# The last attention block of a fused layer split into 384 queries and 128 dense ones

## What was changed

The last block is divided. Its first 384 queries (WIDTHS, SUBS) do the 64 rounds at 384 columns. The other 128 (LONE) then do 16 rounds of their own, each with 4 key tiles, so that a round again has 1024 columns a sigmoid; beside these rounds the 384 go through projection, norms, routing, ranks and scatter. Their tiles are 13. The 128 aren't scattered: all 8 experts and the shared one are applied to all of them, and VectorE adds each expert's output times its weight (comb, zero for those not chosen). The tail is units 0 to 13 of the 384, then units 0 to 8 of the 128; their expert weights are loaded from the end of the attention on. VectorE makes carried unit 14, then the projection and norms of the 128, then carried unit 15; it routes the 128 behind unit 0 of the 384. Outputs of the units up to the last of the 384 are copied by ScalarE instead of VectorE, the filler matmuls are gone, and the finish of the block before stands between the first seven units of the 128.

```diff
+LONE = NB + 1
+WIDTHS = (TB, TB, TB, TB - P, P)
+SUBS = (SUB, SUB, SUB, SUB - 1, 1)
+LAST_ROUNDS = ROUNDS // SUB
+TOTAL = NB * ROUNDS + LAST_ROUNDS
+LAST_NT = 13
+LAST_NU = LAST_NT + 1
...
+TAIL = [(NB, u) for u in range(LAST_NU)] + [(LONE, u) for u in range(E + 1)]
...
 def parts_in(i, k):
 
+    if i == NB:
+        return [(NB - 1, *CARRIED_PARTS[0])] if k == CARRIED[0] else []
...
                 sp.wait_ge(tile_ready, i)
                 if late(i):
-                    for t in range(3):
+                    for t in range(5):
                         load_weights(i, t)
+                    for t in (NT - 5, NT - 4):
+                        save_y(i - 1, t)
                     for n in range(3):
                         load_tiles(i, n)
-                    for t in range(5):
-                        load_weights(i, 3 + t)
-                        save_y(i - 1, NT - 5 + t)
-                    for t in range(8, NT):
+                    for t in range(5, 8):
                         load_weights(i, t)
-                        if t >= 10:
+                        save_y(i - 1, NT - 8 + t)
+                    for t in range(8, LAST_NT + E):
+                        load_weights(i, t)
+                        if 10 <= t < 10 + LAST_NT:
                             save_y(i, t - 10)
-                    for t in range(5, NT):
+                    for t in range(LAST_NT + E - 10, LAST_NT):
                         save_y(i, t)
                     return
...
+            scatter(NB, (0, 1, 2, 4, 5, 6))
             gather(NB - 1, range(8))
-            gather(NB, (0, 4, 1, 5, 2, 6, 3, 7))
+            gather(NB, (0, 4, 1, 5, 2, 6))
...
+            def outputs(i, u):
+
+                act.wait_ge(down_mm, unit_no(i, u) + 1)
+                src, dst = (shared_bank(i).rearrange("p (s d) -> p s d", s=SUB)[:, 0:SUBS[i - 1], :], acc_of(i)) if u == 0 else (y_bank(i, u), y_rows(i)[:, u - 1, :])
+                nc.scalar.activation(dst, src, ACT.Identity, scale=scale(S_OUT)).then_inc(y_ready, 1)
...
             def sigmoids(i, k):
                 for half in (0, 1):
                     act.wait_ge(score_mm, i * 2 * ROUNDS + 2 * k + half + 1)
+                    if i == NB - 1:
+                        nc.scalar.activation(
+                            res[:, k % 2, 2 * half:2 * half + 2, 0:WIDTHS[i]], score_banks(i, k, half)[:, :, 0:WIDTHS[i]], ACT.Sigmoid,
+                            bias=-SHARP * THRESH, scale=SHARP / (QK_SCALE * QK_SCALE)).then_inc(sig_done, 1)
+                        continue
...
+            rounds(NB, True)
             for u, part in CARRIED_PARTS:
                 if part == 0:
                     silu(NB - 1, u)
-            for u in range(NU + 1):
-                if u < NU:
-                    silu(NB, u)
-                if u == 0:
+            done = [(NB - 1, NU - LAG + n) for n in range(LAG)]
+            for n, (i, u) in enumerate(TAIL):
+                if n == 1:
+                    top_weights(LONE)
+                silu(i, u)
+                if n == 0:
                     hidden_high(NB - 1, NU - 2)
                     hidden_high(NB - 1, NU - 1)
-                for t in turned_with(u):
-                    tile_copied(NB, t)
-                if u > 0:
-
-                    hidden_high(NB, u - 1)
+                if done[0][0] != LONE:
+                    outputs(*done[0])
+                done = done[1:] + [(i, u)]
+                for t in turned_late(i, u):
+                    tile_copied(i, t)
+                if n > 0:
+
+                    hidden_high(*TAIL[n - 1])
+            hidden_high(*TAIL[-1])
...
+                elif i == NB:
+                    g, s = k // (ST // SUB), k % (ST // SUB) * SUB
                 elif s == 0:
                     pe.wait_ge(q_staged[g], i * 16)
                 for j in range(G):
@@ -877,28 +967,41 @@
                             pe.wait_ge(qk_copied, 4 * NB)
                         banks = score_banks(i, k, j // 2)
                     r = slice(32 * j, 32 * j + 32)
-                    mm = nc.tensor.matmul(banks[:, j % 2, :], kT[r, g, s * P:(s + 1) * P], qT[r, g, :], start=True, stop=True)
+                    if i == NB:
+                        if j % 2 == 1:
+
+                            for m in range(SUB):
+                                for jj in (j - 1, j):
+                                    rr = slice(32 * jj, 32 * jj + 32)
+                                    mm = nc.tensor.matmul(banks[:, jj % 2, m * P:(m + 1) * P], kT[rr, g, (s + m) * P:(s + m + 1) * P],
+                                                          qT[rr, g, TB - P:TB], start=True, stop=True)
+                    else:
+                        mm = nc.tensor.matmul(banks[:, j % 2, 0:WIDTHS[i]], kT[r, g, s * P:(s + 1) * P], qT[r, g, 0:WIDTHS[i]], start=True, stop=True)
...
+                    for m in range(SUB):
+                        for j in range(G):
+                            if m == 0 and j % 2 == 0:
+                                pe.wait_ge(sig_done, i * 2 * ROUNDS + 2 * k + j // 2 + 1)
+                            mm = nc.tensor.matmul(AV[32 * j:32 * j + HD, 0:P], vg[:, s + m, G * g + j, :], res[:, k % 2, j, m * P:(m + 1) * P],
+                                                  start=s + m == 0, stop=s + m == ST - 1)
+                    mm.then_inc(av_mm, 1)
+                    return
...
+            def project_lone():
+
+                for g in range(NG):
+                    pe.wait_ge(coll_ready, NB * NG + g + 1)
+                    mm = nc.tensor.matmul(dispatch_bank(LONE)[:, 0:D], coll[:, g, 0:P], wo_sb[:, g, :], start=g == 0, stop=g == NG - 1)
...
-            values(NB - 1, ROUNDS - 1)
-            project_last(NB)
-            unit_part(NB - 1, *CARRIED_PARTS[0], [])
-            pe.wait_ge(sig_done, 2 * NB * ROUNDS)
-            keep_busy(64)
-            pe.wait_ge(proj_read, NB)
-            turn_tokens(NB)
-            keep_busy(4)
-            route(NB)
-            keep_busy(10)
-            rank(NB, [(diff_ready, NB)])
-            keep_busy(5)
+            rounds(NB, True)
+            values(NB, LAST_ROUNDS - 1)
+            project_lone()
             for u in (NU - 2, NU - 1):
-                n = (NB - 2) * NU + u
+                n = unit_no(NB - 1, u)
 
                 gate(NB - 1, u, [(place_ready, NB)] if u % 2 == 0 else [])
                 hidden_out(NB - 1, u - LAG, [])
                 up(NB - 1, u, [up_read(n - 2)])
-            for u in range(NU):
-                n = (NB - 1) * NU + u
-
-                gate(NB, u, [(gate_clipped, n - 1)])
-                if u == 0:
-                    up(NB, u, [up_read(n - 2)])
-                if u < LAG:
-                    late_out(NB - 1, NU - LAG + u)
-                else:
-                    late_out(NB, u - LAG)
-                if u == 0:
-                    keep_busy(36)
-                turn_tiles(NB, u, [])
-                if u > 0:
-
-                    up(NB, u, [up_read(n - 2)] + ([(y_ready, (NB - 1) * NU + 1)] if u == LAG + 1 else []))
-            for u in range(NU - LAG, NU):
-                late_out(NB, u)
+            done = [(NB - 1, NU - LAG + n) for n in range(LAG)]
+            for i, u in TAIL:
+                n = unit_no(i, u)
+                if (i, u) == (NB, 0):
+                    turn_tokens(LONE)
+
+                gate(i, u, [(gate_clipped, n - 1)])
+                if (i, u) == (NB, 0):
+                    up(i, u, [up_read(n - 2)])
+                    route(LONE)
+                late_out(*done.pop(0))
+                done.append((i, u))
+                if (i, u) == (NB, 0):
+
+                    pe.wait_ge(diff_ready, LONE)
+                for t in turned_late(i, u):
+                    turn_tile(i, t)
+                if (i, u) != (NB, 0):
+
+                    up(i, u, [up_read(n - 2)] + ([(y_ready, unit_no(i, 0) + 1)] if u == LAG + 1 else []))
+            for i, u in done:
+                late_out(i, u)
...
+            def lone_weights(link):
+
+                dve.wait_ge(twt_ready, 2 * LONE)
+                hots = [hot[:, n, 0, :] for n in (0, 1)]
+                link(v.tensor_scalar(comb[:, 0, :], hots[0], weights_of(LONE)[:, 0, 0:1], scale(S_OUT), ALU.mult, ALU.mult))
+                link(v.tensor_scalar(comb[:, 1, :], hots[1], weights_of(LONE)[:, 1, 0:1], scale(S_OUT), ALU.mult, ALU.mult))
+                link(v.tensor_tensor(comb[:, 0, :], comb[:, 0, :], comb[:, 1, :], ALU.add))
...
+                if i == LONE:
+                    if u == 0:
+                        v.tensor_scalar(acc_l[:, 0, :], shared_bank(i)[:, 0:D], scale(S_OUT), None, ALU.mult).then_inc(y_ready, 1)
+                        return
+                    dve.wait_ge(y_ready, unit_no(i, u))
+                    v.scalar_tensor_tensor(out=acc_l[:, 0, :], in0=y_bank(i, u), scalar=comb[:, 0, u - 1:u], in1=acc_l[:, 0, :],
+                                           op0=ALU.mult, op1=ALU.add).then_inc(y_ready, 1)
```

(88 more changed lines are left out.)

255 lines of the change are left out of this document (140 added, 115 removed).

## The computation

```python
q = _l2norm(split_heads(x_norm @ Wq))
k = _l2norm(split_heads(x_norm @ Wk))
v = split_heads(x @ Wv)
align = jnp.einsum('bhtd,bhsd->bhts', q, k)
resonance = jax.nn.sigmoid((align - THRESH) * SHARP)
modulation = resonance * gate_q[..., :, None] * gate_k[..., None, :]
collapse = jnp.einsum('bhts,bhsd->bhtd', modulation, v)
...
topv, topi = jax.lax.top_k(probs, K)
topv = topv / jnp.sum(topv, axis=-1, keepdims=True)
comb = jnp.sum(jax.nn.one_hot(topi, E, dtype=xn.dtype) * topv[..., None], axis=1)
for e in range(E):
    out = out + comb[:, e:e + 1] * _swiglu(xn, gate_up_w[e], down_w[e])
out = out + _swiglu(xn, shared_gate_up_w, shared_down_w)
...
x = x + _layernorm(_L0_attn_ref(_layernorm(x, axis=-1), ...), axis=-1)
x = x + _layernorm(_L0_ffn_ref(_layernorm(x, axis=-1), ...), axis=-1)
```

## Where the time went without the edit

| | us |
|---|---|
| median of 3 runs | 696.33 (696.19 to 696.38) |
| the profiled execution's own time | 694.46 |
| its span | 692.2 |
| attention of the last block (443.80 to 590.65) | 146.85: TensorE busy 141.71, ScalarE 135.47, VectorE 81.69 |
| last collapse starts | 590.65 |
| first clip of an expert tile of the last block | 630.81 |
| norms and residual of the block before, on VectorE (671.05 to 678.60) | 7.6 |

### Profiler output for the unedited kernel

The page is one execution under the profiler, slowest core; times in us unless marked ns, Lnnn a source line. Parts: engine busy times, 40 slices in busy tenths (PEclk is TensorE's granted clock), DMA queues, the critical chain, the costliest instruction groups (busy, mean ns, idle before and its releaser), DMA issues.

```text
span 692.2 us, 20425 instructions
## 1 busy us (share of the span) xinstructions
PE 615.1 (89%) x8499; PEld 260.2 (38%) x8499; DVE 408.3 (59%) x1103; ACT 566.5 (82%) x668; POOL 138.4 (20%) x131
## 2 busy tenths in 40 slices
PE   3667999999999999999989999999899999878960
PEld 2442211111322344442333444423334444557850
DVE  6876274940461455536744566477445664785996
ACT  2689899999899999999989999999899999023640
POOL 2113000000004122110333421103334211040403
PEclk9789999999999999999999999999999999999995
DMA  8710001540006244430353554402534544048921
GB/s 316 256 41 31 32 9 20 223 165 1 9 15 219 94 134 138 139 108 24 95 159 108 152 150 129 124 21 95 150 108 143 151 119 137 0 141 283 392 70 57
DMA packets 47658, 82.34 MB, mean 119 GB/s; under 512 B 5456, under 2 KB 25168, under 8 KB 47568
## 3 DMA queue, kind: packets, MB, share of 16 engines
q1 hardware_dynamic: 45088, 76.31, 34.3%
q0 software_dynamic: 2048, 4.20, 1.9%
q10 hardware_dynamic: 432, 0.54, 0.3%
HBM read 64.59 MB, written 16.45 MB: 117 GB/s over the span
## 4 chain that ended last, share of the span: by engine, by line
PE 69%; ACT 8%; DVE 8%; issue 7%; POOL 3%; DMA 3%; SPq 1%; POOLq 0%; DVEq 0%
PE AV L894 36%; PE GB L976 14%; PE S L880 7%; ACT res L763 5%; PE UO L880 3%; PE GB L920 2%; POOL y_tok L657 1%; PE UO L860 1%; POOL xs_dram L643 1%; DMA ys_dram<-work 1%; POOL res L657 1%; DVE coll L1299 1%; PE GB L909 1%; PE GB L839 1%; DMA x_sb<-in_x 1%
## 5 line engine op out<-in xcount | busy, mean ns | idle before, releaser
L763 ACT ACTIVATE res<-S 128x1024 f32<-128x1024 f32 x348 | 349.5, 1072 | 17.7 <-PE S L880 9.7
L894 PE MATMUL AV<-res,vg 128*8 128x512 f32 x2048 | 304.4, 595 | 1.2 <-DVE coll L1299 1.2
L763 ACT ACTIVATE res<-UO 128x1024 f32<-128x1024 f32 x164 | 176.1, 1074 | 5.9 <-PE S L880 5.6
L669 POOL TENSOR_TENSOR work<-work 128x512 f32<-128x512 f32 x46 | 58.7, 1277 | 259.4 <-DVE work L1433 259.3
L880 PE MATMUL S<-qT,kT 32*128 32x512 f16 x696 | 104.0, 387 | 3.0 <-ACT res L763 2.5
L880 PEld LDWEIGHTS S<-qT,kT 32*128 32x128 f16 x696 | 25.8, 91 | 138.5 <-ACT res L763 85.5
L976 PE MATMUL GB<-xT,gu_ring 128*32 128x128 f16 (+1 forms) x3528 | 74.3, 220 | 3.7 <-DVE work L1459 1.6
L1416 DVE TENSOR_SCALAR work<-GB,scl 128x512 f32<-128x512 f32 x55 | 44.5, 809 | 55.0 <-PE GB L976 54.9
L737 ACT ACTIVATE work<-work,scl 128x512 f32<-128x512 f32 x64 | 47.0, 734 | 29.2 <-DVE work L1416 29.2
L976 PEld LDWEIGHTS GB<-xT,gu_ring 128*32 128x32 f16 (+1 forms) x3528 | 59.4, 97 | 26.5 <-issue 18.3
L643 POOL DMA_INDIRECT xs_dram<-xrow,slot x32 | 31.8, 992 | 184.7 <-issue 144.5
(11 more groups left out here) (255 smaller groups left out, 709.8 us busy)
## 6 DMA issues: line engine op xcount, KB each, us to landing
gu_ring<-gu_dram SPq DMA_DIRECT2D x48, 512.0 KB, 3.6
dn_ring<-dn_dram SPq DMA_DIRECT2D x52, 256.0 KB, 2.9
work<-in_gu SPq DMA_DIRECT2D x8, 512.0 KB, 10.4
gu_dram<-gu_ring SPq DMA_DIRECT2D x8, 512.0 KB, 2.7
kT<-gu_dram SPq DMA_DIRECT2D x8, 512.0 KB, 6.5
ys_dram<-work SPq DMA_DIRECT2D x45, 64.0 KB, 2.8
work<-in_down SPq DMA_DIRECT2D x8, 256.0 KB, 11.0
dn_dram<-dn_ring SPq DMA_DIRECT2D x8, 256.0 KB, 2.9
```

Of the source, the lines that this page charges most:

```text
L669: nc.gpsimd.tensor_tensor(hid[u % 2], prod[u % 2], sg[u % 2], ALU.mult).then_inc(hid_ready, 1)
L763: nc.scalar.activation(res[:, k % 2, 2 * half:2 * half + 2, :].rearrange("p h t -> p (h t)"), score_banks(i, k, half).rearrange("p h t -> ...
L894: mm = nc.tensor.matmul(AV[32 * j:32 * j + HD, :], vg[:, s, G * g + j, :], res[:, k % 2, j, :], start=s == 0, stop=s == ST - 1)
```

## Timing with the edit

Slower: a run takes 3.0% more time than it did.

The changed kernel takes 716.48 us (median of 4 runs, 715.15 to 717.75), the kernel before beside it 696.26: a ratio of 1.0301, 95% interval 1.0267 to 1.0334. It is slower by 3.0%, 20 us. The profiled execution took 715.15 us, with a span of 713.0.

What follows compares the result with a forecast made beforehand. Attention was taken as held by ScalarE and TensorE together, with a serial tail of 101.5 us behind it. Attention +13, first tile -17.7, tiles +21 and end -9 gave about +7.3 us: 703.5 us, 8 in 10 within 696.5 to 709.0.

Steps and rivals of the forecast that it cites:

- the attention: Last block's attention: 64 rounds shortened to about 126 us, 16 full rounds of 34 us added; together +13 us.
- The terms behind it: Tail after the last collapse: first tile clipped -17.7 us, tiles and dense experts +21, end -9.
- The relief: Last block's 64 rounds at 384 columns: from 146.85 to about 126 us, with TensorE's values at three quarters of their columns.
- the 16: Rounds of the 128 queries after the 64: two sigmoids each at the full 1.04 us, 34 us on top.
- One sigmoid at 384 columns: ScalarE in the last block's 64 rounds: estimated 0.80 us a sigmoid, against 1.04 us before.
- First tile clipped: Start of the tail: about 22.5 us after the last collapse instead of 40.2, -17.7 us.
- Tiles and dense experts: Tail units: 6 more 14.4 us, second shared unit 1.5, finish 7.6, copies' removal gives back 2.5; +21 us.
- End: After the last output: the gather is hidden and 12.5 us remain of 21.4, -9 us.
- The other side: Tail: unit loop at 2.1 us, finish in VectorE's gaps, 11 us less, near 692 us; faster by over 0.2%: chance 0.12.

## Afterwards

### Why the prediction was wrong

The prediction was slower by 7 us, 703.5 us; measured were 716.48 us, 20 us more than the 696.26 before. The direction held. One term of its sum failed, the attention: forecast +13 us, measured +27.0. The terms behind it stood.

**The main cause.** Splitting the last block of 512 queries into 384 and 128 adds 16 rounds of attention that took 37.6 us, and the 64 rounds, now of 384 columns, give back only 10.5 us (138.7 to 128.2). The tail, from the last collapse to the end, gains 6.8 us. With 0.6 us that the two traces differ by beforehand, that is the 20.8 us between the spans. The narrower rounds alone, put into the kernel before, saved 7.8 us. The new waits of TensorE and the half clock behind them are the smaller part. With one collapse of VectorE moved ahead, transposition, routing and ranks two rounds later, and filler matmuls in the tail, the kernel still took 709.17 us, 13 us more than before: the three edits took back 7.3 of the 20 us. The second of them only moved its wait (2.12 us stayed); by my estimate what is left there costs about 5 us at most (the wait, and half of the 6 us at half clock behind it), so without it the kernel would still take about 704.

**Why 64 narrower rounds give back so little.** Before, ScalarE and TensorE were both nearly full in them (31.9 and 34.5 of the last 35.7 us). A quarter fewer columns took 23.6 us off ScalarE's busy time in the 64 rounds (128.7 to 105.1), but only 14.9 off TensorE's (133.6 to 118.7). The expert units of the block before are all placed there, and their matmuls do not shrink with the queries: afterwards TensorE was busy 30.0 of 30.4 us in the last group of 16 rounds, ScalarE 26.4. With the expert products cut to one pass of three, that group took 27.4 us. From the first collapse to the first tile that TensorE turns nothing was gained: 45.4 us before (451.94 to 497.31), 46.2 after (452.49 to 498.67). TensorE was idle for 7.0 of the 46.2 us, 5.4 of them in waits for VectorE, which has the norms, routing and ranks of the block before to do. The longest wait was 2.72 us, with a clock of 0.50 behind it. Starting the transposition two rounds later moved that wait to a later step of the chain (2.12 us) and shortened the stretch to 44.7 us. The 10.5 us are those of one profiled execution. In three others with the same 64 rounds (the narrow rounds alone among them) these took 130.4 to 132.0 us, 7 to 8 us less than before.

**Why 16 rounds cost 37.6 us.** Each has two full sigmoids of 1.04 us, 33.3 us in all. The forecast of 34 us missed a wait. In VectorE's program the collapse of the first head group of the 128 stood behind the norms of the 384, and it ran at 594.20, straight after them; TensorE waited 4.94 us and ran at half clock for some 6 us. With that collapse moved ahead the stage took 31.8 us and the kernel 711.54. ScalarE was busy for 30.3 of the 31.8 us, and TensorE, with hardly any expert work there, for 28.1: its 128-column matmuls alone nearly fill these rounds, and cost more than the 14.9 us that the narrower rounds took off it. The Trainium skill, "TensorE: Matmul & The Clock Gate", section "Part 1: The HAM clock gate", says that the array's clock drops to 1.2 GHz when the engine has been idle and comes back to 2.4 GHz once it has been busy; this trace agrees, with 0.50 from 594 to 600 behind the wait and 1.00 through the stage when the wait was 1.1 us.

**Where the step went wrong.** The forecast gave the attention +13 us: the 64 rounds from 146.85 to 126 us, a relief of 20.9 us, and 34 us for the 16. The relief is the term that failed; 10.5 us were measured. Its start value was misread: the last block's rounds begin at the collapse at 451.94, not at 443.80, and took 138.7 us, so the window had taken in 8.1 us of the block before. The window's own row could have told: it counts 544 value matmuls, where the 64 rounds have 512. The end value of 126 us was given without a working. That it lies near the measured 128.2 us is partly luck, as the same relief taken from 138.7 us would have given 118. What the forecast had wrong is thus how much time a quarter fewer columns give back beside expert matmuls that stay as they are. The 16 rounds add the other 3.6 us of the 14 us missed: their wait cost 5.8 us, and without it they took 31.8 us, 2.2 less than forecast.

**What held.** One sigmoid at 384 columns: forecast 0.80 us, measured 0.81. The Trainium skill, "ScalarE: Activation LUTs", section "What ACT_TABLE_LOAD costs", gives 186 ns and 0.833 ns a column for an instruction with immediate scale and bias, as here; by that page I would estimate 0.83 and 1.04 us for 768 and 1024 columns, and the trace has 0.81 and 1.04. First tile clipped 22.5 us after the last collapse: 21.2. Tiles and dense experts: +21 us forecast, +21.4 measured (40.0 to 61.3); the parts of this term were not measured apart. With the output copies on ScalarE a unit fell from 2.40 us to 2.26 in the last ten of the 384's tiles; the first three took 2.8 on average. End: 12.5 us forecast, 12.2 measured.

**The other side.** The prediction's strongest way to a faster kernel, 692 us, was a unit of 2.1 us and a finish of the block before hidden in VectorE's gaps. Neither came: 2.26 us a unit, and the finish stretched the units of the 128 (clips at 676.51, 680.10 and 683.72, 3.6 us apart).

**What stays open.** With the collapse moved ahead and half of each sigmoid of the 128 left out, their 16 rounds fell only from 31.8 to 28.4 us. TensorE was then busy for 24.8 us and waited 3.5 us for VectorE; what longer matmuls in place of the 128-column ones would save was not tried. Nor was it tried to move expert units beside the 16 rounds. With the collapse moved ahead TensorE was idle there for 3.7 us (28.1 of 31.8 busy), so the room for them is small as long as the matmuls are this short.

### What to carry to other kernels

Work split off to hide a serial stage behind it is paid in full where it stands alone, and is given back only as far as the engine that holds the remaining part is the one relieved. Price the relief by that engine's untouched work (here expert matmuls) and by the chains beside the rounds that do not shrink with them (here VectorE's norms, routing and ranks), not by the share of columns. And take the edges of a stage from its own first and last instruction, and count its instructions: here an edge 8 us off put 8 us into the relief, and 544 matmuls where 512 belong showed it.

### What the runs showed of the hardware that I had not expected

A wait of TensorE of 2.72 us, with TensorE fully busy before it, was followed by a granted clock of 0.50 from 468 to 474, one of 4.94 us by 0.50 from 594 to 600, and with the transposition later one of 2.12 us by 0.50 from 474 to 480; behind one of 1.11 us it stayed at 1.00. The low clock itself cost little where another engine held the stage. With fillers the clock was 1.00 instead of 0.73 between the last collapse and the first tile, and that stretch got only 0.7 us shorter (21.2 to 20.5).

The same work also took two lengths. In the last 16 of the 384-column rounds TensorE paused for 0.75 and 1.22 us in the kernel with the narrow rounds alone, and the profile names nothing that released it; with the collapse moved ahead it paused at the same two places (0.89 and 1.22 us). The rounds took 32.9 us in both. The profile of the changed kernel has neither pause and 30.4 us. The cause is open.
